# A graph layer on one core: W2's split moved to VectorE, the Gelu table loaded early, the last block finished tile by tile, and TensorE fillers added and removed

## What was changed

In the edge phase the fillers also run in turns with a fifth quad. In the combining stage the 16 and the 3 fillers around the first half of the last block's sums are gone. In the feed-forward TensorE gets 40 fillers before its first transposes and 28 behind them; the high part of W2 is made by VectorE between the `low` steps of the first half block and no longer by ScalarE; ScalarE loads its Gelu table right behind the copies of W1; W2 is fetched ahead of b1; the last half block is normed and added one tile at a time.

```diff
@@ edge phase, tensor
-                    if ahead(last, p, 3) and kind in FILLED and not special:
+                    if ahead(last, p, 3) and kind in FILLED:
                         keep_clock(q)
@@ combine, tensor
             keep_clock(20)
             sums(NS - 2, 0, SUP)
-            keep_clock(16)
             sums(NS - 1, *ENDS[0])
-            keep_clock(3)
             sums(NS - 1, *ENDS[1])
@@ experts, sync: W2 before b1
             for e in range(2):
+                sp.dma_start(w2_in[:, e, :, :], W2[...]).then_inc(s_w2_in, 16)
+            for e in range(2):
                 sp.dma_start(b1c[:, e, :], b1[...]).then_inc(s_b1, 16)
-            for e in range(2):
-                sp.dma_start(w2_in[:, e, :, :], W2[...]).then_inc(s_w2_in, 16)
...
-            sp.wait_ge(s_res, NS + 1)
+            sp.wait_ge(s_res, NS + 2)
             sp.dma_start(out[split:at, :]..., res[:, b, HALVES[0][1]:SUP - 1, :])
+            sp.wait_ge(s_res, NS + 3)
             sp.dma_start(out[at:N, :], res[0:LAST, b, SUP - 1, :])
@@ experts, vector
-            def mixture_w2(e):
+            def mixture_w2(step):
+                e, low_part = divmod(step, 2)
+                if not low_part:
+                    dve.wait_ge(s_w2_in, 32)
+                    V.tensor_scalar(w2[:, HIGH, e, :, :], w2_in[:, e, :, :], a[:, 7, 2 + e:3 + e], None, ALU.mult
+                                    ).then_inc(s_w2_high, 1)
+                    return
                 dve.wait_ge(s_w2_high, e + 1)
                 V.scalar_tensor_tensor(out=w2[:, LOW, e, :, :], ...).then_inc(s_w2, 1)
...
+            def tail(h, lo, hi):
+                link(statistics((h // 2) * SUP + lo))
+                tail_statistics(lo, hi)
+                tail_center(h // 2, NS + lo - HALVES[1][0], lo, hi)
+                tail_add(h // 2, lo, hi)
...
-            dve.sem_inc(s_mix, 1)
...
-            for e in range(2):
-                mixture_w2(e)
             for n in range(UNITS):
+                if n < 4:
+                    mixture_w2(n)
                 low(0, n)
...
                     if n % 2 == 1 and lo + n // 2 < hi:
+                        if n > 1 and h == BLOCKS - 1:
+                            tail(h, lo + n // 2 - 1, lo + n // 2)
                         add(t + n // 2)
-                        if n > 1:
+                        if n > 1 and h < BLOCKS - 1:
                             statistics(t + n // 2 - 1)
+                if h == BLOCKS - 1:
+                    tail(h, hi - 1, hi)
+                    continue
@@ experts, scalar
-            act.wait_ge(s_mix, 1)
-            for e in range(2):
-                high_w2(e)
-            nc.scalar.activation(warm[:], a[:, 7, 2:3], ACT.Gelu)
+            nc.scalar.activation(warm[:], ident[:, 0:1], ACT.Gelu)
             act.wait_ge(s_b1, 32)
...
-            for h in range(BLOCKS - 2, BLOCKS):
-                deviations(h - (NS - 1), *HALVES[h % 2])
+            deviations(NS - 1, *HALVES[0])
+            for g in range(*HALVES[1]):
+                deviations(NS + g - HALVES[1][0], g, g + 1)
@@ experts, tensor
+            keep_clock(40)
             for k in range(2):
                 transposes(0, k)
+            keep_clock(28)
```

More of the change, by code:

```diff
@@ L1681, in experts @@
         (s_par, s_chain, s_lg, s_e, s_ee, s_idx, s_w1_in, s_w1_high, s_w1, s_b1, s_b2_in, s_b2, s_w2_in, s_w2_high, s_w2,
-         s_y, s_tp, s_yT, s_yT_low, s_h, s_act, s_low, s_o, s_read, s_yb, s_xb, s_res, s_var, s_dev, s_stored, s_mix) = (
+         s_y, s_tp, s_yT, s_yT_low, s_h, s_act, s_low, s_o, s_read, s_yb, s_xb, s_res, s_var, s_dev, s_stored) = (
             sem(n) for n in ("par", "chain", "lg", "e", "ee", "idx", "w1_in", "w1_high", "w1", "b1", "b2_in", "b2", "w2_in",
                              "w2_high", "w2", "y", "tp", "yT", "yT_low", "h", "act", "low", "o", "read", "yb", "xb",
-                             "res", "var", "dev", "stored", "mix"))
+                             "res", "var", "dev", "stored"))
         block = ctx.enter_context(nc.Block())
@@ L1729, in _ @@
             for e in range(2):
+                sp.dma_start(w2_in[:, e, :, :], W2[ds(chosen[e], 1), :, :].rearrange("a (f p) d -> p (a f) d", p=P)
+                             ).then_inc(s_w2_in, 16)
+            for e in range(2):
                 sp.dma_start(b1c[:, e, :], b1[ds(chosen[e], 1), :].rearrange("a (f p) -> p (a f)", p=P)
                              ).then_inc(s_b1, 16)
-            for e in range(2):
-                sp.dma_start(w2_in[:, e, :, :], W2[ds(chosen[e], 1), :, :].rearrange("a (f p) d -> p (a f) d", p=P)
-                             ).then_inc(s_w2_in, 16)
             for e in range(2):
@@ L1918, in _ @@
                     if n % 2 == 1 and lo + n // 2 < hi:
+                        if n > 1 and h == BLOCKS - 1:
+                            tail(h, lo + n // 2 - 1, lo + n // 2)
                         add(t + n // 2)
-                        if n > 1:
+                        if n > 1 and h < BLOCKS - 1:
                             statistics(t + n // 2 - 1)
+                if h == BLOCKS - 1:
+                    tail(h, hi - 1, hi)
+                    continue
                 done = statistics(s * SUP + hi - 1)
[L1923 to L1926, removed]
+                if h == BLOCKS - 2:
                     link(done)
                     tail_statistics(lo, hi)
-                    tail_center(s, h - (NS - 1), lo, hi)
+                    tail_center(s, NS - 1, lo, hi)
                     tail_add(s, lo, hi)
+                elif h % 2 == 1:
+                    link(done)
         @block.scalar
@@ L1948, in gelu @@
                 nc.scalar.activation(unit, unit, ACT.Gelu, bias=bias).then_inc(s_act, 1)
[L1950 to L1953, removed]
             def deviations(n, lo, hi):
@@ L2020, in tile, with keep_clock @@
                 done.then_inc(s_o, 1)
+            def keep_clock(n):
+                for _ in range(n):
+                    nc.tensor.transpose(bank[6][:, 0:P], ident[:], ident[:])
+            keep_clock(40)
             for k in range(2):
                 transposes(0, k)
+            keep_clock(28)
             for h in range(-1, BLOCKS):
```

## The computation

```python
xn = _layernorm(x)                                        # x: 6250 x 256
x = x + gnn(xn, edge_index) + mix(xn)                     # 100000 directed pairs, twice, and self loops
y = _layernorm(x)
# feed-forward: two experts of eight, the same two for every row
top_w, top_i = top_k(routing_weights, 2); top_w = softmax(top_w)
h = gelu(y @ W1[e] + b1[e])                               # 256 -> 512
f = sum over the two e of top_w[e] * (h @ W2[e] + b2[e])  # 512 -> 256
x = x + layer_norm(f + y, gamma, beta)
```

## The kernel as it stood

| | before |
|---|---|
| time, median of 3 (lowest, highest) | 2491.54 us (2485.59, 2494.65) |
| profiled execution: its own time / its span | 2483.8 / 2481.7 us |
| mean granted TensorE clock | 0.944 |
| TensorE / VectorE / ScalarE / GpSimd busy | 90% / 72% / 61% / 67% |
| fillers on TensorE in the edge phase | 960, the first at 669.6 us |
| clock 2147 to 2151 us, 20 fillers | 4.51 us for the 20 |
| granted clock 2100 to 2140 / 2160 to 2180 / 2180 to 2200 us | 0.50 / 0.50 / 0.84 |
| granted clock 2400 to 2460 us | 1.00 |

### Profiler output for the unedited kernel

One profiled execution on the slowest core, in us unless ns is written; L12 is line 12 of the kernel. 1 busy time (PEld: TensorE's weight loads), 2 busy tenths in 40 slices (PEclk: granted clock), 3 DMA queues, 4 the chain that ended last, 5 costly groups with the idle time before them and its releaser, 6 DMA issues. The chain is left out here.

```text
span 2481.7 us, 66282 instructions
## 1 busy us (share of the span) xinstructions
PE 2232.3 (90%) x12298; PEld 1760.3 (71%) x12299; DVE 1795.4 (72%) x5275; ACT 1501.5 (61%) x4518; POOL 1662.0 (67%) x1810
## 2 busy tenths in 40 slices
PE   6799999999999998999999999989989994689998
PEld 5666767767677776777676776666766763679997
DVE  8676777767777887776766766777777778856665
ACT  5657666666566665576666666666666662255553
POOL 6777777777777777777777777777777775432220
PEclk9899999999999999899999999999999996589999
DMA  7444444444444444434444444444444440010001
GB/s 206 120 115 123 121 124 122 128 124 122 110 111 110 110 109 110 109 107 111 110 111 110 110 111 110 129 122 123 123 121 124 123 120 16 5 39 16 31 16 45
DMA packets 123162, 254.81 MB, mean 103 GB/s; under 512 B 32168, under 2 KB 72390, under 8 KB 122950
## 3 DMA queue, kind: packets, MB, share of 16 engines
q0 software_dynamic: 75200, 211.53, 31.3%
q1 hardware_dynamic: 34190, 27.98, 3.9%
q10 hardware_dynamic: 13560, 13.07, 1.8%
HBM read 239.44 MB, written 13.01 MB: 102 GB/s over the span
## 5 line engine op out<-in xcount | busy, mean ns | idle before, releaser
L856 POOL DMA_INDIRECT ed_rows<-xl_dram,ed_idx x1564 | 1481.2, 947 | 494.6 <-issue 417.2
L1385 PE MATMUL bank<-ed_rows,ed_hot 128*128 128x264 f32 x3224 | 1012.9, 429 | 115.3 <-DVE acc L1192 111.1
L1192 DVE TENSOR_TENSOR acc<-acc,bank 128x264 f32 x1612 | 688.7, 427 | 226.4 <-issue 130.7
L1385 PEld LDWEIGHTS bank<-ed_rows,ed_hot 128*128 128x128 f32 x3224 | 542.3, 197 | 331.4 <-DVE acc L1192 196.7
L1186 DVE TENSOR_TENSOR ed_rows<-ed_rows,bank 128x512 f32<-128x512 f32 (+1 forms) x806 | 543.3, 674 | 181.4 <-issue 99.1
L973 ACT COPY ed_hotT<-bank 128x512 f32<-128x512 f32 x403 | 235.9, 585 | 663.4 <-PE bank L1356 663.4
L1374 PEld LDWEIGHTS bank<-node_logit,ed_hotT 128*128 128x128 f32 x3224 | 454.0, 192 | 193.5 <-issue 167.5
L1374 PE MATMUL bank<-node_logit,ed_hotT 128*128 x3224 | 502.6, 269 | 26.9 <-issue 11.3
L986 ACT ACTIVATE ed_apart<-iota_row,dst_loc 128x128 f32<-128x128 f32 x1612 | 515.3, 394 | 3.6
L1356 PE MATMUL bank<-ident,ed_hot 128*128 128x128 f32 x1612 | 260.0, 287 | 7.3 <-ACT ed_hot L990 7.1
L990 ACT ACTIVATE ed_hot<-ed_apart 128x512 f32<-128x512 f32 x403 | 253.8, 630 | 12.8
(11 more groups left out here) (275 smaller groups left out, 1925.7 us busy)
## 6 DMA issues: line engine op xcount, KB each, us to landing
ed_rows<-xl_dram SPq DMA_DIRECT2D x3072, 1.0 KB
ed_rows<-xl_dram,ed_idx POOLq DMA_INDIRECT x1564
ed_key_exp<-in_x ACTq DMA_DIRECT2D x47, 256.0 KB
xl_dram<-acc SPq DMA_DIRECT2D x6, 924.0 KB
out<-ex_res SPq DMA_DIRECT2D x6, 896.0 KB
fr_xin<-in_x SPq DMA_DIRECT2D x5, 896.0 KB, 7.6
ex_w_in<-in_L_ffn_W SPq DMA_DIRECT2D x2, 512.0 KB, 4.3
ex_res<-in_L_ffn_W SPq DMA_DIRECT2D x2, 512.0 KB, 5.9
```

The costliest lines, as they stand in the source:

```text
L856: nc.gpsimd.indirect_dma_start(out=rows[:, m, :], out_offset=None, in_=xl_dram, in_offset=bass.IndirectOffsetOnAxis(ap=idx[:, m:m + 1], ax ...
L1192: V.tensor_tensor(into, into, bank[m % 2][:, 0:ROW], ALU.add).then_inc(s_added, 1)
L1385: nc.tensor.matmul(bank[m % 2][:, 0:ROW], hot[:, q.ring % U, m, :], rows_of(q)[:, row, :], start=True, stop=True).then_inc(s_sum, 1)
```

## Measured

The edit hardly moved the run time (-0.19%).

| | before | changed |
|---|---|---|
| median (lowest, highest), 20 runs each | 2490.05 us (2485.16, 2496.71) | 2485.8 us (2479.19, 2491.51) |
| ratio of the times, 95% interval | | 0.9981 [0.9973, 0.9989] |
| profiled execution: its own time / its span | 2483.8 / 2481.7 us | 2485.5 / 2483.7 us |
| mean granted TensorE clock in it | 0.944 | 0.948 |

The change makes the kernel 4.3 us faster by the medians. The profiled execution of the changed kernel, though, is 2.0 us longer than that of before. So the two spans must not be subtracted as a whole; they are cut into stages here. A stage begins with its first instruction: the edge phase ends with ScalarE's table load of the combining stage, the opening runs from the router's product to the first matmul with W2, the tail from the last group of 72 such matmuls to the end of the span.

What follows compares the result with a forecast made beforehand. GpSimd's gathers were taken to pace the edge phase, four fifths of the time. Edge +1, combining -0.6, opening -1.5 and tail -0.7 sum to -1.8 us of 2491.5; predicted 2489 us, range 2480 to 2497.

Steps and rivals of the forecast that it cites:

- Edge phase, forecast +1 us: Fillers in about nine fifth-quad turns fill idle time at GpSimd's 4.5 us a quad; late-starting turns add tenths: +1 us.
- the 26 us that were named as the way to slower: Edge phase: fillers don't fit fifth-quad turns and delay gathers, 9 x 5 x 0.57 us, 2515 us; chance 0.05 slower by over 0.5%.
- a steadier clock buys nothing: Edge phase: GpSimd's gathers set the pace, so a steadier TensorE clock there gains nothing.
- Combining stage, forecast -0.6 us: Before the last block's sums: the 16 removed fillers lie in a wait, the last three on the path: -0.6 us.
- Opening, forecast -1.5 us: Feed-forward start waits for ScalarE's W2 parts, table load and first Gelu; moving the first two nets -1.5 us.
- Tail, forecast -0.7 us: Kernel's end: adding one tile at a time shortens the finish, but two earlier tails delay the last add 2 us: -0.7 us.

## Review

### Why the prediction was right about the size and wrong in its steps

The prediction was 2489 us, 1.8 us below before, with 0.91 on a change within 0.5%. The change measured 4.3 us, 0.19%, so the range and the verdict held; the forecast sum, -1.8 us, was less than half of it.

**What the outcome is made of.** No single part carries it. The surest, and in the pair of traces the largest, is the tail, the stretch from the last 72 matmuls with W2 to the end: 1.4 us, 19.0 to 19.1 us in the four traces with the old tail against 17.7 to 17.75 in the four with the new one. It fell when it alone was changed in the kernel before and rose when it alone was put back in the changed one; these two kernels ran at 0.9990 [0.9976, 1.0003] and 0.9985 [0.9971, 0.9998] of the kernel before. Next to it come the combining stage (0.5 us in the pair of traces, 1.2 us by the means of four traces each, 98.9 to 103.3 us with its old fillers and 100.2 to 100.6 without) and the opening of the feed-forward (0.8 us in the pair). In the edge phase the traces have fewer waits of GpSimd for TensorE with the fillers in fifth-quad turns; how much of that reaches the time was not resolved. About 0.4 us more lies outside the span: a run's time exceeded its span by 2.2 us on average before and by 1.8 us after, and what that is stays open.

**Edge phase, forecast +1 us: the wrong step.** The prediction gave a turn with a fifth quad 18 gathers of GpSimd at 1.25 us, 4.5 us a quad, and concluded that fillers there just fill idle time. Such a turn has 16: SyncE fetches the fifth quad's rows (3072 single-row transfers for 12 quads), and its gathers last 20.0 us, 4.0 us a quad. TensorE needs longer than that even without the fillers: in one such turn its five quads took 21.6 us before and 22.2 us with the fillers. A set adds 0.44 us of work at full clock and not 0.6. It can afford this because the next turn has four quads, took 18.6 us in both kernels, and no gather had to wait meanwhile. With these fillers as the only change the ratio to the kernel before was 0.9992 [0.9978, 1.0007], so the 26 us that were named as the way to slower did not come.

The step behind it was wrong as well: that a steadier clock buys nothing where GpSimd sets the pace. In the changed kernel with these fillers taken out, the clock fell to 0.50 for about 12 us near 1570 us and GpSimd's gathers waited 1.9 and 3.3 us for TensorE, so a dip of the clock does cost time there. That these fillers prevent such dips is less sure. TensorE spent 101 us at half clock on average behind the first filler in the four traces without them and 80 us in the four with them, but the changed kernel had the dip near 1570 us too, and the kernel before did not. In the four traces without the fillers such waits came to 8.9 us on average in the turns that can have fillers, in the four with them to 4.6 us, while in the turns ahead, whose code is the same, both had 3.4 us. That speaks for a gain of up to 4 us. The timed runs bound it only from 5.5 us faster to 1.7 us slower, and 4 us beside the other parts is more than the whole change measured, so the likely size is 0 to 2 us. That is an estimate: the other parts leave 1.2 us of the 4.3 by the pair of traces (with the 0.4 us outside the span taken off) and about 0.5 us where the combining stage is put at its mean of 1.2 us, and the ratio of these fillers alone gives 2 us. Four traces of each kind are few, and how a filler in one turn keeps the clock two turns later was not shown.

**Combining stage, forecast -0.6 us.** The prediction put the 16 removed fillers into a wait and only the last three on the path. The pair of traces has -0.5 us, but the reason was incomplete, and the agreement is in part luck: where TensorE's clock rose late, the 16 lay on the path as well (103.3 us), and where it rose early the stage was shorter with the fillers (98.9 us) than in any trace without them (100.2 to 100.6 us). The Trainium skill says in TensorE: Matmul & The Clock Gate, Part 1, that the number of slow matmuls before the clock rises differs from run to run of the same kernel. The traces agree: the 28 sums behind the 20 fillers took 3.40 us in one execution of this code and 6.13 us in another.

**Opening, forecast -1.5 us: the mechanism was off.** The prediction had the first Gelu and its table load set the opening. The first Gelu did move forward by 2.2 us, counted from the router's product, but the first matmul with W2 by only 0.8 us: in both traces TensorE worked without a pause through the first half block once W1 was there, and in the changed one the Gelu waited 1.9 us for TensorE. The gain is in the 12 matmuls behind the first six, 3.8 us at a granted clock of 0.76 before and 3.1 us at 0.97 after. With only the 68 fillers added to the kernel before, the opening took 30.2 us; with only these taken out of the changed one, 30.3 us; with the old opening in three traces 31.3 to 31.8 us. The late Gelu was close to the path all the same: in one trace of the old order, with W2 1 us later, TensorE waited for it (31.5 us).

The clock explains these times, but which part of the change moved it is open. In the four traces without the 68 fillers it rose 3.2, 3.95, 4.9 and 6.0 us after the first matmul with W1, though TensorE had done the same just ahead, so the 30.3 us may be an early rise by chance. With the fillers it rose 2.8, 3.3 and 3.3 us after that matmul in three traces; in the fourth it was still full for the first 0.8 us and rose at 4.2 us. So the fillers seem to spare the late rises; four traces against four do not prove it. They did not do what they look made for: TensorE idled 3 us or more for W1 behind the last filler, and the first six matmuls took 2.90 us at half clock in all traces but one, where they took 2.22 us.

**Tail, forecast -0.7 us: right up to the last store, mis-sized behind it.** Norming and adding tile by tile shortens the work behind the last add, and the tails of the two earlier tiles come first in VectorE's order: they pushed the last add back by 1.7 us (2 were forecast). The last store was issued 0.7 us earlier, 13.5 and not 14.2 us after the first of the last 72 matmuls. The term that was missing is the store: before, two stores were issued 0.41 us apart and the span ended 4.9 us after the second; now the first goes 2.7 us ahead, and the end comes 4.2 to 4.3 us after the last. That is the other 0.7 us. Whether the old end waited for the last store or for the larger one just ahead of it was not separated.

### What to carry to other kernels

Before a change of a few microseconds is judged by a pair of profiles, compare the stages whose code is the same: here they differed by 4 us, as much as the whole effect. Count whose queue issues each transfer before giving a turn its pace. An engine that paces a stage still waits when another engine, usually just fast enough, drops to half clock: the 1.9 and 3.3 us here. Filler work that ended 3 us or more before the real work left that work at half clock in three of four traces here, and filler in front of ready work cost or gave back what the moment of the clock's rise made of it.

### What the runs showed of the hardware that was not expected

- The pace of GpSimd's gathers differs between executions of the same instructions: a turn of 16 mostly took 20.01 us in four of the eight traces, 20.03 in two and 20.06 in two. Over 98 turns 0.05 us is 5 us.
- The granted clock of an execution goes with its time: over the 20 runs of the changed kernel the correlation is -0.77, with 2479.2 us at 0.952 and 2491.5 us at 0.937.
- The execution ended 4.2 to 4.3 us after the issue of its last store in the four traces where the store ahead was 2.7 us earlier, and 4.85 to 4.9 us after it in the four where a larger one had been issued just 0.41 us ahead.
- The moment at which TensorE's granted clock rises differs between executions of the same instructions: 3.2 to 6.0 us after the first matmul with W1 in four traces.
